# Four graph layers on one core: fp32 messages as the stationary side of the segment sums, and an fp32 look-up

**Profile.** How to read it: one execution, slowest core, us unless ns; L and a number is a source line. 1 busy time by engine, 2 the same in 40 slices (tenths; PEclk the granted TensorE clock), 3 DMA queues, 4 the chain that set the end, 5 groups by cost and what they waited for, 6 DMA issues and landing times.

```text
span 2230.1 us, 40094 instructions
## 1 busy us (share of the span) xinstructions
PE 1294.9 (58%) x11885; PEld 926.3 (42%) x11895; DVE 961.0 (43%) x2677; ACT 279.1 (13%) x527; POOL 1245.5 (56%) x1281
## 2 busy tenths in 40 slices
PE   4354544554524655666564688888202778875656
PEld 2344544544523544545453466666100333433112
DVE  6576676676671232222222655555300001026445
ACT  2111111111101121212111111111000000010000
POOL 1777777777567777777777777777774000000000
PEclk9555555555555555555555555555555998996778
DMA  5545545555212222222222000000003887897999
GB/s 175 172 139 170 170 149 170 159 159 171 91 30 58 78 78 76 78 76 76 81 74 60 1 0 0 1 0 0 1 0 122 335 342 308 342 290 143 218 216 189
DMA packets 189640, 278.67 MB, mean 125 GB/s; under 512 B 45486, under 2 KB 146922, under 8 KB 183210
## 3 DMA queue, kind: packets, MB, share of 16 engines
q1 hardware_dynamic: 149546, 236.95, 34.7%
q0 software_dynamic: 40064, 41.32, 7.6%
HBM read 221.87 MB, written 56.29 MB: 125 GB/s over the span
## 4 chain that ended last, share of the span: by engine, by line
POOL 43%; issue 19%; DMA 16%; DVE 9%; PE 9%; SPq 3%; ACT 1%; DVEq 1%; POOLq 0%; ACTq 0%
POOL rings L625 24%; POOL pairs_by_src L636 19%; DMA big<-pairs_by_src 9%; DMA rings<-relation_rows,idx_ring 5%; PE acc L862 4%; SPq L483 3%; PE work L862 2%; DVE rings L1204 2%; DVE big L1536 1%; DVE rings L1206 1%; DVE big L1222 1%; DVE work L1168 1%; PE work L1090 1%; DMA relation_rows<-big 1%; ACT big L731 1%
## 5 line engine op out<-in xcount | busy, mean ns | idle before, releaser
L822 PE MATMUL acc<-rings 128*128 128x64 bf16 x4992 | 504.9, 238 | 335.3 <-DVE rings L1174 286.1
L625 POOL DMA_INDIRECT rings<-relation_rows,idx_ring x416 | 415.6, 999 | 179.9 <-issue 173.2
L636 POOL DMA_INDIRECT pairs_by_src<-dup_val,idx_by_src x416 | 422.8, 1016 | 151.5 <-issue 130.7
L625 POOL DMA_INDIRECT rings<-attention_rows,idx_ring x416 | 396.0, 952 | 132.0 <-issue 126.2
L822 PEld LDWEIGHTS acc<-rings 128*128 128x128 bf16 x4992 | 306.7, 117 | 380.4 <-issue 346.6
L853 PE MATMUL work<-attend_mem,rings 128*128 x2496 | 325.6, 232 | 214.4 <-DVE rings L1151 213.5
L853 PEld LDWEIGHTS work<-attend_mem,rings 128*128 128x128 bf16 x2496 | 259.9, 104 | 280.9 <-issue 222.0
L1204 DVE TENSOR_SCALAR rings<-iota_bf,col_local 128x256 bf16<-128x256 bf16 x832 | 211.7, 289 | 12.9 <-DVE work L1168 12.9
L654 POOL DMA_INDIRECT big<-support_rows,ext_node x4 | 3.8, 959 | 336.5 <-DMA support_rows<-big 335.6
L1410 DVE TENSOR_TENSOR rings<-work,rings 128x512 f32<-128x512 f32 x52 | 36.0, 692 | 327.4 <-DMA rings<-attention_rows,idx_ring 276.1
L862 PE MATMUL work<-big,attend_mem 128*64 128x512 f32 x300 | 78.7, 621 | 142.5 <-DMA big<-pairs_by_src 140.1
(11 more groups left out here) (279 smaller groups left out, 1419.8 us busy)
## 6 DMA issues: line engine op xcount, KB each, us to landing
big<-pairs_by_src SPq DMA_DIRECT2D x50, 1536.0 KB, 9.7
pairs_by_src<-zeros SPq DMA_DIRECT2D x25, 1792.0 KB, 8.9
big<-pairs_by_src SPq DMA_DIRECT2D x72, 512.0 KB, 13.1
big<-key_rows SPq DMA_DIRECT2D x52, 512.0 KB, 4.3
rings<-local_rows SPq DMA_DIRECT2D x52, 256.0 KB, 3.3
big<-pairs_by_src SPq DMA_DIRECT2D x10, 1280.0 KB, 8.5
rings<-relation_rows,idx_ring POOLq DMA_INDIRECT x416
pairs_by_src<-dup_val,idx_by_src POOLq DMA_INDIRECT x416, 2.1
```

The lines of the kernel that those rows point to most:

```text
L625: pool.indirect_dma_start(ring[h][:, u, 0:width], None, table, bass.IndirectOffsetOnAxis(ap=idx_ring[h][:, u:u + 1], axis=0),).then_inc(ga ...
L636: pool.indirect_dma_start(pairs_by_src, bass.IndirectOffsetOnAxis(ap=idx_by_src[:, t:t + 1], axis=0), pair_val[:, t:t + 1], None).then_inc ...
L822: m = pe.matmul(there[:, w * D:(w + 1) * D], hot, parts[h][:, u, k * D:(k + 1) * D], start=False, stop=False, skip_group_check=True)
```

**Starting point.**

| | before |
|---|---|
| time, median of 3 | 2232.81 us |
| time of the profiled execution | 2232.01 us |
| its span | 2230.1 us |
| PE busy | 1294.9 us (58%) |
| PE weight loads | 926.3 us (42%) |
| DVE (VectorE) busy | 961.0 us (43%) |
| ACT (ScalarE) busy | 279.1 us (13%) |
| POOL (GpSimd) busy | 1245.5 us (56%) |
| chain that ended last, largest shares | POOL 43%, issue 19%, DMA 16%, DVE 9%, PE 9% |
| mean granted TensorE clock | 0.593 |

**Computes.**

```python
# layer 0: relation messages, mean over the incoming edges
hw  = einsum('nd,rdf->rnf', h, weight_r)            # 8 relations
M   = segment_sum(hw[etype, src] / deg[dst], dst)   # deg = incoming edges
x  += where(deg > 0, relu(0.2*h + 0.8*M), h)
# layer 1: attention
e   = tanh(concat(h[src], h[dst]) @ W_attn.T + b_attn) @ w_out
a   = exp(e - segment_max(e, dst)[dst]);  a = a / segment_sum(a, dst)[dst]
x  += segment_sum(a[:, None] * h[src], dst)
# layer 2: Chebyshev gates; layer 3: graph convolution, both with
#   segment_sum(w[:, None] * x[src], dst)
```

**Change tried.** Each gathered row gets a 65th column of ones, so that the count comes with the sum. The row (128 x 65, fp32) is the stationary operand and the one-hot (128 x 128, now fp32) the moving one, so a tile needs two matmuls and no parts; the sums lie transposed in seven PSUM banks (features on partitions), and are copied out by ScalarE and VectorE and turned back by 25 matmuls (`turn_nodes`). In "agg" the edge's weight is multiplied into the one-hot, and ScalarE only copies the rows. The look-up's table and its transposed one-hots are fp32, with two matmuls a tile for six. A ring's rows come free, half by half of eight tiles, when TensorE has used them; before they came free after VectorE's first subtraction. The core of the diff:

```diff
-    ACC_BANKS = -(-(NB + 1) * D // BANK)
-    COUNTS = ACC_BANKS * BANK - 4 * (NB + 1)
-    assert COUNTS >= (NB + 1) * D
+    D1 = D + 1
+    PER_BANK = BANK // D1
...
-        rows = [carve(row_ring[h], 0, [H, D])[0] for h in range(2)]
+        rows = [rows2[h][:, :, 0:D1] for h in range(2)]
...
-            for kept, shape in ((onehot, [H, 2 * P]), (onehot_lo, [H, P]), (onehot_hi, [H, NB]), (hi_parts, [H, 3 * NB])):
+            view, at = carve(hot_ring[h], at, [H, 2 * P])
+            onehot.append(view)
+            for kept, shape in ((onehot_lo, [H, P]), (onehot_hi, [H, NB]), (hi_parts, [H, 3 * NB])):
...
-        attend_mem = sb("attend_mem", [P, (NB + 1) * 3 * D // 2])
-        attend_dst, _ = carve(attend_mem, 0, [NB + 1, 3 * D], BF16)
+        attend_mem = sb("attend_mem", [P, (NB + 1) * D])
+        attend_dst, _ = carve(attend_mem, 0, [NB + 1, D])
...
-            def gather(key, table, ring, width, stores):
+            def gather(key, table, ring, width, stores, shares):
 
                 pool.wait_ge(table_stored[key], 16 * stores)
                 with pool.Fori(0, IT) as it:
                     for h in range(2):
-                        pool.wait_ge(rows_free[key], it * 2 + h + 1)
                         pool.wait_ge(idx_copied[key], it * 2 + h + 1)
-                        pool.nop(nofuse=True)
                         for u in range(H):
+                            if u % (H // shares) == 0:
+                                pool.wait_ge(rows_free[key], it * (2 * shares) + (h * shares + u * shares // H + 1))
+                                pool.nop(nofuse=True)
                             pool.indirect_dma_start(
...
-            pool.wait_ge(slot_free["agg"], FREED)
+            pool.wait_ge(nodes_turned, 2)
...
-            def split_messages(key, index=None):
-
-                if index is not None:
+            def feed_relations():
+
+                for h in range(2):
+                    copy_indices(idx_rel, 0, h, idx_copied["rel"])
+                with act.Fori(0, IT - 1) as it:
                     for h in range(2):
-                        copy_indices(index, 0, h, idx_copied[key])
-
-                def step(it, last):
+                        act.wait_ge(gathered["rel"][h], (it + 1) * (16 * H))
+                        copy_indices(idx_rel, it + 1, h, idx_copied["rel"])
+
+            def copy_rows():
+
+                with act.Fori(0, IT) as it:
                     for h in range(2):
...
+                        act.wait_ge(slot_free["agg"], it * 2 + h + 1)
+                        act.activation(rows[h][:, :, :], edge_rows[:, bass.ds(it * (2 * H) + h * H, H), :], ACT.Copy
+                                       ).then_inc(rows_copied, 1)
+
+            def take_sums(key):
+
+                act.wait_ge(slot_free[key], FREED)
+                for i in range(0, MAIN + 1, 2):
+                    w = min(BANK, NODES - i * BANK)
+                    act.activation(sums_t[0:D1, i * BANK:i * BANK + w], banks[i][0:D1, 0:w], ACT.Copy).then_inc(sums_by_act, 1)
...
-            def add_up(key, counted):
+            def add_up(key):
 
                 with pe.Fori(0, IT) as it:
                     for h in range(2):
                         _, at = nc.values_load_multi_w_load_instructions(
                             block_at[0:1, bass.ds(it * (2 * H) + h * H, H)], engines=[PE_ENGINE], min_val=0, max_val=NB - 1,
                             skip_runtime_bounds_check_because="a node's block, below NB")
-                        pe.wait_ge(onehot_ready[key], it * 2 + h + (2 if key == "rel" else 1))
+                        pe.wait_ge(onehot_ready[key], it * 2 + h + 1)
+                        if key == "rel":
+                            pe.wait_ge(gathered[key][h], (it + 1) * (16 * H))
+                        else:
+                            pe.wait_ge(rows_copied, it * 2 + h + 1)
                         for u in range(H):
-                            there = acc[:, bass.ds(at[u] * D, 2 * D)]
-                            n, what = counted(it, h * H + u)
-                            counts_there = acc[:, bass.ds(at[u] * 3 + COUNTS, 6)]
                             for w in range(2):
-                                hot = onehot[h][:, u, w * P:(w + 1) * P]
-                                for k in range(3):
-                                    m = pe.matmul(there[:, w * D:(w + 1) * D], hot,
-                                                  parts[h][:, u, k * D:(k + 1) * D],
-                                                  start=False, stop=False, skip_group_check=True)
-                                m = pe.matmul(counts_there[:, 3 * w:3 * w + n], hot, what,
+                                m = pe.matmul(node_sums[:, bass.ds(at[u] * P + w * P, P)], rows[h][:, u, :],
+                                              onehot[h][:, u, w * P:(w + 1) * P],
                                               start=False, stop=False, skip_group_check=True)
                             if key == "rel":
-                                m = pe.matmul(work[0][:, 0:3 * NB], onehot_lo[h][:, u, :], hi_parts[h][:, u, :],
-                                              start=False, stop=False, skip_group_check=True)
-                                m = pe.matmul(work[2 + h][:, u * 7:(u + 1) * 7], eq[h][:, u, :],
+                                if u % (H // 2) == H // 2 - 1:
+                                    m.then_inc(rows_free[key], 1)
+                                m = pe.matmul(degree_bank[:, degree_at:degree_at + 3 * NB], onehot_lo[h][:, u, :],
+                                              hi_parts[h][:, u, :], start=False, stop=False, skip_group_check=True)
+                        if key == "rel":
+                            pe.wait_ge(dups_read, it * 2 + h + 2)
+                            for u in range(H):
+                                m = pe.matmul(dup_bank[:, u * 7:(u + 1) * 7], eq[h][:, u, :],
                                               dup_right[:, bass.ds(it * (2 * H) + (h * H + u), 1), :]
                                               .rearrange("p a c -> p (a c)"), start=True, stop=True, skip_group_check=True)
                         m.then_inc(slot_free[key], 1)
+
+            def turn_nodes(k):
+
+                pe.wait_ge(sums_by_act, (k + 1) * (MAIN // 2 + 1))
+                pe.wait_ge(sums_by_dve, (k + 1) * (MAIN // 2))
+                for b in range(NB):
+                    c = b // PER_BANK * BANK + b % PER_BANK * D1
+                    t = pe.matmul(acc[:, c:c + D1], sums_t[0:D1, b * P:(b + 1) * P], ident[0:D1, 0:D1],
+                                  start=True, stop=True, skip_group_check=True)
+                t.then_inc(nodes_turned, 1)
...
 
@@ -846,14 +852,10 @@
                         pe.wait_ge(onehot_ready[key], it * 2 + h + 1)
                         pe.wait_ge(bank_read, it * 2 + h + 1)
                         for u in range(H):
-                            there = (attend_dst[:, :, :].rearrange("p b c -> p (b c)")
-                                     [:, bass.ds(at[u] * (3 * D), 6 * D)])
+                            there = (attend_dst[:, :, :].rearrange("p b c -> p (b c)")[:, bass.ds(at[u] * D, 2 * D)])
                             for w in range(2):
-                                for part in range(3):
-                                    m = pe.matmul(work[2 + h][:, u * D:(u + 1) * D],
-                                                  onehot_t[h][:, w, u * P:(u + 1) * P],
-                                                  there[:, (3 * w + part) * D:(3 * w + part + 1) * D],
-                                                  start=(w == 0 and part == 0), stop=False, skip_group_check=True)
+                                m = pe.matmul(work[2 + h][:, u * D:(u + 1) * D], onehot_t[h][:, w, u * P:(u + 1) * P],
+                                              there[:, w * D:(w + 1) * D], start=(w == 0), stop=False, skip_group_check=True)
...
+                                         dup_mask[:, :].unsqueeze(1).to_broadcast([P, H, 4]), ALU.mult
+                                         ).then_inc(dups_read, 1)
+
+            def relation_hots():
+
+                dve.sem_inc(rows_free["rel"], 4)
+                dve.sem_inc(keys_read, 2)
+                dve.wait_ge(table_stored["rel"], 16 * 5)
                 with dve.Fori(0, IT) as it:
                     for h in range(2):
                         cols = bass.ds(it * (2 * H) + h * H, H)
...
+                        dve.wait_ge(slot_free["rel"], it * 2 + h + 1)
+                        take_dups(it, h)
+                        dve.tensor_tensor(onehot_hi[h][:, :, :],
+                                          iota_row[:, 0:NB].unsqueeze(1).to_broadcast([P, H, NB]),
+                                          col_hi[:, cols].unsqueeze(2).to_broadcast([P, H, NB]),
+                                          ALU.is_equal).then_inc(hi_ready, 1)
```

(137 more changed lines are left out.)

98 lines of the change are left out of this document (13 added, 85 removed).

**Forecast.** GpSimd's 1,248 indirect issues were taken to set the pace up to about 1,705 us. Gains of 10 us (scatters), 8 us (layer-0 gathers) and 4 us (seam) made 2,233 - 22 = 2,211 us, range 2,188 to 2,232 us.

**Outcome.** The kernel now needs 0.9% more time.

| | before | after |
|---|---|---|
| median time (10 runs each) | 2232.68 us | 2252.66 us |
| ratio after to before, 95% interval | | 1.009 (1.0077 to 1.0104) |
| profiled execution: time, span | 2232.01, 2230.1 us | 2260.89, 2259.1 us |
| PE busy; weight loads | 1294.9; 926.3 us | 1294.6; 1036.6 us |
| DVE busy | 961.0 us | 909.5 us |

What follows compares the result with a forecast made beforehand.

Steps and rivals of the forecast that it cites:

- what can move is GpSimd's pace: Up to about 1,705 us: issues took 1.56 us beside VectorE operations with two fp32 inputs, 1.01 us beside a quieter stretch.
- the change removes what slows the issues, the subtractions with two fp32 inputs: Layer 0 and "agg": the splitting's and weighting's subtractions go, about 0.7 us each, two and three in every eight tiles.
- the other side: GpSimd's issues: fp32 one-hots write twice the bytes, 0.05 us on each of 1,100 issues, 2,266 us; slower had 0.08.
- 10 us from the scatters beside "agg": Scatters beside "agg": 273 of them get shorter by 0.035 us each, 10 us in all.
- 8 us from layer 0: Layer 0: its 416 gathers get shorter by about 0.02 us each, 8 us in all.
- 4 us at the seam: Between layer 0's last rows and the scatter indices: 4 us of the 20.8 us wait go.
- The later table of the attention layer: Attention's table: turning back delays it some 9 us, but staged at 661.7 and needed at 690.7 us, it stays hidden.
- TensorE keeps up: Matmuls beside the issues: a tile's come to 0.9 us, 1.2 us unpipelined, against 1.3 us an issue; the look-up keeps up.
- That idle time was worth nothing directly: End of "agg": VectorE already idles 110.9 us until GpSimd is done, so shortening "agg" gives nothing directly.

**Why the prediction was wrong.**

The forecast was 2,211 us (2,188 to 2,232), a gain of 22 us; measured were 2,252.7 us, a loss of 20 us.

**Main cause.** The time to about 1,705 us goes by the pace of GpSimd's 1,248 indirect DMA issues, and the change made VectorE's compares keep these issues waiting. The fp32 one-hots of the look-up are made by compares of 1,024 columns that take 745 ns each in the median, where the bf16 ones took 479 ns. An issue in which one begins 0.2 to 0.5 us after its start ends 116 to 120 ns behind the compare's end (44 of 46 cases); the layer-1 gathers went from 952 to 994 ns, 416 x 0.042 = 17.5 us. With these compares cut into four pieces each, and nothing else changed, the gathers took 951 ns and the kernel 2,231.6 us, 21 us less. In layer 0 the gathers went from 999 to 1,028 ns, 416 x 0.029 = 12 us, and what they lost away from the two-input operations, beside little but compares, rose from 0.4 to 16.7 us in all. With a second operator on layer 0's fp32 compares of 256 columns, which starts the next one 60 ns later, the gathers took 988 ns, and the kernel 2,240.5 us for 2,255.5 us with the look-up's compares in that form alone. For layer 1 the cause is shown. For layer 0 it is shown that the timing of these compares costs the time, and not that their fp32 output as such does: no run put bf16 one-hots back there.

**Step: "what can move is GpSimd's pace".** Right as to the place. Both the loss and the two remedies are in the length of the issues, and GpSimd's waits for other engines hardly moved, but for the 5 us behind layer 0.

**Step: the change removes what slows the issues, the subtractions with two fp32 inputs.** This is the step that failed: its sum counted only what was taken away. It took its price for a late issue from two-input operations (1.56 us beside them), and put what the new fp32 compares cost the issues at nothing, without a reason, but for the 8% left to the other side. What the runs showed in its place: the gathers lengthened by 17.5 us in all in layer 1 and by 12 us, net of what was gained, in layer 0. The same compare with an fp32 output runs at half the rate: from the medians of 1,024 and 256 columns, (745 - 343)/768 = 0.52 ns a column, where bf16 took (479 - 280)/768 = 0.26. It lasts 1.6 times as long, and between 720 and 1,190 us the issues beside the look-up's compares lost 17.3 us in all over an undisturbed issue, where they had lost 2.6 us. The Trainium skill, "VectorE: DVE Perf Modes", section "What auto-detection actually checks", says that the engine takes its mode 2x_2P (two results a cycle) if a single source and the destination are in SBUF with outermost sizes both even or equal, and 4x_2P if every tensor is 16-bit with steps of one too; the measured rates agree with that factor of two.

**Step: the other side, "0.05 us on each of 1,100 issues".** That fp32 one-hots could hold GpSimd up was named and given 8%, but put down to the doubled bytes; with the look-up's compares cut in four the bytes stayed and its cost in layer 1 went. It cost 0.029 and 0.042 us on 832 gathers and nothing on the scatters (1,016 to 1,006 ns in the mean).

**Term: 10 us from the scatters beside "agg", 8 us from layer 0.** The 368 scatters gained 2.7 us. The stretch from which the 10 us were read, 1,240 to 1,600 us, held 12 issues behind "agg" too, at 1,394 ns in the mean, beside work that the change leaves as it was; in "agg" alone the issues had been at 988 ns (1,252 to 1,576 us) and fell to 976 ns (1,276 to 1,461 us of the kernel after). In layer 0 the gain was there but overlaid: with both remedies the issues beside two-input operations lose 9.6 us where they had lost 17.9 us, about the 8 us forecast, and the others still lose 5.2 us for 0.4. The stretch as a whole came out no shorter, 547.6 us for 546.9.

**Term: 4 us at the seam.** Right: GpSimd's wait for the scatter indices fell from 20.8 to 15.9 us. The later table of the attention layer stayed hidden too: its first gather starts 0.3 us behind the 48th scatter in both kernels.

**Term: TensorE keeps up.** Right in effect, wrong in its price. 416 tiles with two fp32 matmuls each are 832, and the look-up's row counts 1,664 records: one fp32 matmul stands as two in the trace. The prediction's 0.22 us for 128 moving fp32 columns came from a row in which every transposition is counted twice as well (11.0 us in 50 records for 25 of them), so that one had cost 0.44 us. In the changed kernel such a matmul took 0.35 us of busy time in layer 0, at a granted clock of 0.76, and 0.22 us in "agg" at 2.4 GHz; the look-up's, with 64 moving columns, took 368.1/832 = 0.44 us at 1.2 GHz. It still fitted: in layer 0 GpSimd waited 6.4 us for TensorE where it had waited 6.7 us for VectorE, and "agg" ended so early that VectorE idled 237.7 us for the scatters, 110.9 us before. That idle time was worth nothing directly, as forecast.

**What stayed of the idea.** With the look-up's compares cut in four and layer 0's one-hots made with a second operator the same change runs in 2,222.3 us, 0.994 of the kernel before (0.992 to 0.996). In its trace the gain lies in the wait for the scatter indices (16.3 us for 20.8) and in the scatters (67.4 and 481.4 us for 69.5 and 483.7), and none of it in the two stretches of gathers (547.6 and 527.4 us for 546.9 and 527.7).

**What to carry to other kernels.**

Where GpSimd's DMA issues set the pace, look at every VectorE instruction beside them by the length of one instruction, not by its share of busy time: cutting 1,024-column compares into 256-column pieces cost VectorE 56 us of busy time and gave the kernel 21 us. Short pieces are no remedy by themselves: eight short fp32 compares in a row in layer 0, where they had alternated with bf16 ones, made the kernel 17 us slower. Changing a type from bf16 to fp32 on an engine off the path can cost time on the path. Two streams that repeat with nearly the same period should be looked at in the timeline, not in means; and before an fp32 matmul is priced from a row, check that its count matches the number in the code.

**What the runs showed of the hardware that had not been expected.**

- What an issue of GpSimd's lost depended on how far into it VectorE's operation reached. A 1,024-column bf16 compare beginning 0.3 to 0.4 us into an issue cost it 16 ns on average (961 for 945), an fp32 one 264 ns (1,212 for 948), 26 cases each.
- Waiting goes both ways: compares of 0.23 to 0.34 us took up to 0.50 us while an issue stood beside them.
- Rows of eight short fp32 compares, one every 0.263 us, shut GpSimd out to the row's end in 15 issues of layer 0 (1.9 to 3.1 us) and let it in otherwise; rows of eight such compares in the look-up never did (mean 951 ns). What decides between the two is open. In layer 0's alternating order it did not happen, with or without the 60 ns of a second operator; no run gave that operator to a row of eight.
- TensorE's granted clock was higher in the changed kernel. Layer 0 went from 0.50 all through to a mix of both levels, and "agg" to full speed, 2.4 GHz (columns: busy time of PE, PEld, DVE, ACT, POOL, then the granted clock, DMA share and GB/s; the kernel after):

```profile
500.00:600.00 100.00, 50.81 (x436) 47.91 (x433) 58.75 (x260) 1.88 (x9) 74.08 (x73) 0.76 0.45 141
...
1000.00:1100.00 100.00, 66.98 (x305) 65.33 (x305) 30.61 (x46) 18.14 (x33) 76.53 (x78) 0.50 0.25 74
...
1300.00:1400.00 100.00, 100.00 (x919) 100.00 (x917) 78.61 (x230) 18.71 (x29) 75.11 (x78) 1.00 0.02 0
```

In the kernel before, TensorE was at 1.2 GHz (0.50) in "agg" too, at 84.56 us busy of 100. The look-up stayed at 0.50 at 67 us busy of 100. GpSimd's issues set the pace in all three stretches, so no gain of time from the clock is seen.
